# A two-layer decoder on one core: order of the expert stage's products, masks and second biases

## The chip, the core and the metric

The kernel runs on one core of a Trainium2 chip. Time is device microseconds of one execution of the whole program, lower is better. The core has TensorE (matrix products into PSUM), VectorE (DVE), ScalarE (ACT), GpSimd (POOL) and SyncE (SP) for transfers; they run beside each other and wait for each other by semaphores. PE is TensorE's row of products, PEld its row of weight loads. A product of 32-bit floats is recorded as two passes, each with a load of its own.

## The reference

Four sequences of 512 tokens of width 128 go through two post-norm layers; each layer is self-attention, cross-attention with a context of 154 rows, and a feed-forward part, each followed by x = layernorm(x + part). The change touches the feed-forward part of layer 0, where each token goes to one of 32 experts:

```python
logits = x_flat @ router_w.T + router_b
routed_idx = jnp.argmax(logits, axis=-1)

def expert_mlp(w1, b1, w2, b2):
    h = jax.nn.relu(x_flat @ w1 + b1)
    return jax.nn.relu(h @ w2 + b2)
y_all = jax.vmap(expert_mlp)(weights1, bias1, weights2, bias2)
out_flat = y_all[routed_idx, jnp.arange(n)]
```

Each expert has 32 hidden values.

## The kernel before

The four sequences run as two turns of a loop (TURNS) with two sequences side by side, the streams s = 0 and 1 (`both`). Each stream has four PSUM banks, `bank(s, 0)` to `bank(s, 3)`, of 128 x 512 f32. All orders are written out by hand, one instruction stream per engine; TensorE's is the list at the end of its block. `mm` (line 520) is the helper that records every product, so L520 in a row is a product of any stage; rows of the trace are told apart by the tiles.

The expert stage works on all 32 experts at once. The 1024 hidden values are eight chunks (EC = 8) of 128 (four experts each). For each chunk c and stream s:

- `hidden_product(c, s)`: w1 of four experts (128 active rows, f32; tile c_w) times the turned tokens xT, 512 columns, into `bank(s, c % 3)`. From c = 3 on it waits for the relu of c − 3, which read this bank. The two products of c = 0 and 1 come earlier, beside the choice of the expert.
- `hidden_mask(c, s)`: adds −1e30 to hidden values of experts that the token did not choose: sel_b (32 active rows, bf16) times the one-hot rows less one (`ohm`). It signals `c_h`. The first one waits for VectorE's `ohm` (line 1531).
- relu with the first bias from PSUM into `hid[s]` in SBUF: ScalarE (line 1187, signal `c_ha`) for even c, VectorE (line 1535, signal `c_hv`) for odd c.

`out_c(s)` then waits for all relus of its stream (four `c_ha` and four `c_hv`) and forms the output sums in `bank(s, 3)`: for each of four token tiles (NT = 4, 128 tokens each) eight products of 128 active rows (hid times w2) and one product of 32 active rows (one-hot rows `ohT` times the second bias b2; tile c_b). Tiles written to PSUM are PS in a row, `hid`, `ohT` and `ohm` lie in arena_q. When out_c has signalled `branch`, VectorE takes the residual (line 1374, with the outer relu), the statistics (lines 1357, 1361) and, after GpSimd's inverse deviation (lines 451, 453), the normalised rows x_tm (line 1367). VectorE also adds the biases of the next cross-attention's context there (lines 1581 to 1592), which TensorE's `e_context(s)` formed right behind out_c(s). `turn_rows(6, s)` (line 541) is TensorE's next reader of x_tm.

Of the kernel before, what the change touches and what calls it, by code (L numbers as in the profile page):

```python
# [29 lines left out]
P = 128  # L30
NT = S // P
# [16 lines left out]
E, EH = 32, 32  # L48
EC = E * EH // P
# [67 lines left out]
def build(nc, io, out):  # L117
    with ExitStack() as ctx:
        def sb(name, shape, dt=F32):
            return ctx.enter_context(nc.sbuf_tensor(name, shape, dt))  # L120
# [44 lines left out]
        w2 = sb("c_w2", [P, EC, P])  # L165
        b2 = sb("c_b2", [E, P])
# [27 lines left out]
        def view(arena, at, *shape):  # L194

            n = int(np.prod(shape))
            v = arena[:, at:at + n]
            if len(shape) == 2:
                v = v.rearrange("p (a b) -> p a b", b=shape[1])
            if len(shape) == 3:  # L200
                v = v.rearrange("p (a b c) -> p a b c", b=shape[1], c=shape[2])
            return v
# [41 lines left out]
        ohT = [view(a, 512, S) for a in arena_q]  # L244
        ohm = [a[:, 1024:1024 + S // 2].bitcast(BF16) for a in arena_q]
        hid = [view(a, 1280, EC, S) for a in arena_q]
# [39 lines left out]
        def bank(s, i, n=1):  # L286
            return PS[s][:, i * BANK:(i + n) * BANK]
# [204 lines left out]
        def _(pe):  # L492
# [14 lines left out]
            for c in range(FC):  # L507
                mm = pe.transpose(bank(0, 2)[:, c * P:(c + 1) * P], wp_t[:, c, :], ident)
# [9 lines left out]
            with pe.Fori(0, TURNS) as turn:  # L518
                def mm(out_, lhsT, rhs, start=True, stop=True):
                    return pe.matmul(out_, lhsT, rhs, start=start, stop=stop, skip_group_check=True)  # L520
# [254 lines left out]
                def turn_onehot(s):  # L775
                    pe.wait_ge(c_oh[s].sem, c_oh[s].at(turn, 1))
                    for t in range(NT):
                        m = pe.transpose(bank(s, 2)[0:E, t * P:(t + 1) * P], oh[s][:, t, :], ident)
                    m.then_inc(c_ot[s].sem, 1)

                def hidden_product(c, s):
                    if c == 0:
                        pe.wait_ge(s_wC, 16 * 4)
                    if c >= 3:
                        relu_done = (c_ha, c_hv)[(c - 3) % 2][s]
                        pe.wait_ge(relu_done.sem, relu_done.at(turn, (c - 3) // 2 + 1))
                    mm(bank(s, c % 3), w1[:, 4 * c:4 * c + 4, :].rearrange("p e h -> p (e h)"), xT[s][:, W:], stop=False)

                def hidden_mask(c, s):

                    if c == 0:
                        pe.wait_ge(c_ov[s].sem, c_ov[s].at(turn, 1))
                    mm(bank(s, c % 3), selb[:, c, :], ohm[s][0:E, :], start=False).then_inc(c_h[s].sem, 1)

                def out_c(s):
                    pe.wait_ge(c_ha[s].sem, c_ha[s].at(turn, 4))
                    pe.wait_ge(c_hv[s].sem, c_hv[s].at(turn, 4))
                    for t in range(NT):
                        cols = slice(t * P, (t + 1) * P)
                        for c in range(EC):  # L800
                            mm(bank(s, 3)[:, cols], hid[s][:, c, cols], w2[:, c, :], start=c == 0, stop=False)
                        m = mm(bank(s, 3)[:, cols], ohT[s][0:E, cols], b2[:], start=False)
                    m.then_inc(branch[s].sem, 1)


# [33 lines left out]
                def e_context(s):  # L839

                    pe.wait_ge(s_wE, 16 * 5)
                    mm(bank(s, 1)[:, 0:SC], ew_kv[:, 0:P], cT[s][:])
                    mm(bank(s, 0)[:, 0:P], cT[s][:, 0:P], ew_kv[:, P:2 * P])
                    mm(bank(s, 0)[:, P:2 * P], cTr[s].rearrange("p h j -> p (h j)"),
                       ew_kv[:, P:2 * P]).then_inc(e_kv[s].sem, 1)
# [109 lines left out]
                both = range(STREAMS)  # L955
# [38 lines left out]
                for k in range(2 * XU + 3):  # L994
                    u, s, v, o = k // 2, k % 2, (k - 1) // 2, (k - 1) % 2
# [25 lines left out]
                for s in both:  # L1021
                    turn_onehot(s)
                for c in range(EC):
                    for s in both:
                        if c >= 2:
                            hidden_product(c, s)
                        hidden_mask(c, s)
                for s in both:
                    out_c(s)
                    e_context(s)  # L1030
# [735 lines left out]
```

## Time and profile before

| | |
|---|---|
| runs | 1054.51, 1047.24, 1056.44 us |
| median | 1054.51 us |
| profiled execution | 1055.26 us |
| its span | 1053.4 us |
| mean granted clock of TensorE | 0.913 of full |
| TensorE busy | 917.1 us (87%) |
| VectorE, ScalarE, GpSimd busy | 615.1, 393.7, 77.9 us |

The span is the profiled execution from its first to its last instruction on the core, the execution's own time lies 1.9 us over it. The two turns of the loop take the expert stage at about 334.8 to 384.6 us and 847.2 to 898.3 us of the span. TensorE's clock is granted at one of two levels, 1.00 (2.4 GHz) or 0.50 (1.2 GHz) of full; a value between them is a mean over a stretch.

### The profile page before, as it was taken

The numbers are of one execution on the slowest core, as the hardware profiler recorded it, in microseconds if no ns is written. First come the engines' busy times: TensorE is split into PE (matmuls) and PEld (weight loads), VectorE is DVE, ScalarE is ACT, GpSimd is POOL, SyncE is SP. The second block draws the span as 40 slices with busy tenths as digits, with TensorE's granted clock in tenths as the row PEclk, the third lists the DMA queues.
The fourth block names the chain that finished last, engine by engine and source line by source line (L and its number), as shares of the span: only waits on it lengthen the run. The fifth ranks groups of instructions, "written<-read, shape, count | busy, mean of one in ns | idle before, by whom it ended". The sixth has DMA issues, their size and how long they took to land.

```text
span 1053.4 us, 24249 instructions
## 1 busy us (share of the span) xinstructions
PE 917.1 (87%) x10215; PEld 626.2 (59%) x10215; DVE 615.1 (58%) x1335; ACT 393.7 (37%) x726; POOL 77.9 (7%) x167
## 2 busy tenths in 40 slices
PE   3979888999998996789879797899999989678995
PEld 2654635777777475258556454377777746453764
DVE  4696934656654346743567887456656453748245
ACT  2642224555551213043345331365555320310532
POOL 2021200000000010000121111000000000000011
PEclk9995989999999999679789898999999989975989
DMA  8000000000000000000010000000000000000000
GB/s 218 4 4 1 1 1 1 2 1 2 1 2 2 1 1 1 1 2 4 1 49 4 2 2 1 0 2 1 2 1 1 2 0 1 1 1 1 4 2 21
DMA packets 14565, 9.06 MB, mean 9 GB/s; under 512 B 5817, under 2 KB 13782, under 8 KB 14454
## 3 DMA queue, kind: packets, MB, share of 16 engines
q1 hardware_dynamic: 14006, 7.40, 2.7%
q8 instruction: 84, 1.38, 0.6%
q14 instruction: 27, 0.22, 0.1%
q10 hardware_dynamic: 256, 0.05, 0.0%
q0 software_dynamic: 192, 0.01, 0.0%
HBM read 6.41 MB, written 1.05 MB: 7 GB/s over the span
## 4 chain that ended last, share of the span: by engine, by line
PE 73%; DVE 16%; ACT 5%; issue 4%; DMA 1%; POOL 1%; SPq 0%; DVEq 0%; ACTq 0%; POOLq 0%
PE PS L520 59%; PE PS L734 10%; DVE mx L1598 2%; PE PS L606 2%; ACT arena_q L1223 1%; DVE bn L1357 1%; DVE mx L1414 1%; DVE arena_w L1419 1%; ACT arena_w L1134 1%; DVE x_tm L1367 1%; PE PS L541 1%; ACT arena_q L1072 1%; DMA arena_w<-in_table_sel 1%; POOL rstd L453 1%; ACT arena_q L1217 1%
## 5 line engine op out<-in xcount | busy, mean ns | idle before, releaser
L520 PE MATMUL PS<-arena_q 128*32 128x64 f32 (+7 forms) x3136 | 234.3, 362 | 19.2 <-ACT arena_q L1072 5.6
L520 PEld LDWEIGHTS PS<-arena_q 128*32 128x32 f32 (+3 forms) x3136 | 131.8, 152 | 81.9 <-issue 29.6
L1072 ACT ACTIVATE arena_w<-PS 128x512 f32<-128x512 f32 x180 | 107.9, 600 | 145.7 <-PE PS L734 126.7
L520 PE MATMUL PS<-arena_w,arena_q 128*64 128x128 f32 (+3 forms) x3200 | 156.1, 263 | 2.1 <-ACT arena_w L1171 1.2
L520 PEld LDWEIGHTS PS<-arena_w,arena_q 128*64 128x64 f32 (+3 forms) x3200 | 118.7, 124 | 43.2 <-issue 39.7
L1484 DVE TENSOR_REDUCE mx<-PS 128x2 f32<-128x1332 f32 x64 | 98.9, 1546 | 70.1 <-PE PS L520 70.1
L734 PE MATMUL PS<-table,arena_w 128*128 128x128 f32 (+1 forms) x768 | 113.6, 284 | 5.8 <-ACT arena_w L1072 5.8
L1171 ACT ACTIVATE arena_w<-PS,nb 128x666 f32<-128x666 f32 x128 | 104.1, 814 | 6.2 <-DVE nb L1486 3.9
L734 PEld LDWEIGHTS PS<-table,arena_w 128*128 128x128 f32 (+1 forms) x768 | 82.6, 143 | 29.6 <-issue 16.1
L1072 ACT ACTIVATE arena_q<-PS 128x512 f32<-128x512 f32 (+6 forms) x60 | 40.8, 709 | 148.8 <-PE PS L520 141.7
L451 POOL TENSOR_TENSOR veps<-mv,epsilon 128x4 f32<-128x4 f32 x36 | 7.2, 200 | 814.4 <-DVE mv L1361 792.4
L1134 ACT ACTIVATE arena_w<-arena_w 128x512 f32<-128x512 f32 x48 | 30.3, 630 | 89.6 <-DVE arena_w L1419 89.6
L1072 ACT ACTIVATE xT<-PS 128x512 f32<-128x512 f32 x20 | 12.0, 598 | 136.7 <-PE PS L541 127.5
L1493 DVE COPY arena_w<-PS 128x512 f32<-128x512 f32 x64 | 44.3, 692 | 22.5 <-PE PS L734 22.5
L1598 DVE TENSOR_REDUCE mx<-PS 128x8 f32<-128x1232 f32 x32 | 44.5, 1436 | 11.8 <-PE PS L520 11.8
L1414 DVE TENSOR_REDUCE mx<-PS 128x8 f32<-128x512 f32 x48 | 33.0, 687 | 30.7 <-PE PS L520 30.3
L1614 DVE RECIPROCAL arena_q<-PS 128x128 f32<-128x128 f32 x16 | 15.3, 958 | 56.9 <-PE PS L520 56.9
L606 PE MATMUL PS<-table,arena_w 128*128 128x128 f32 x192 | 36.1, 317 | 14.2 <-ACT arena_w L1134 13.5
L1374 DVE SCALAR_TENSOR_TENSOR y<-PS,x_tm 128x512 f32<-128x512 f32 x20 | 13.8, 690 | 51.6 <-PE PS L520 51.4
L606 PEld LDWEIGHTS PS<-table,arena_w 128*128 128x128 f32 x192 | 23.0, 156 | 31.0 <-ACT arena_w L1134 19.9
L1498 DVE COPY arena_q<-PS 128x128 f32<-128x128 f32 x64 | 18.6, 290 | 38.2 <-PE PS L520 38.2
L1223 ACT ACTIVATE arena_q<-PS 128x1024 f32<-128x1024 f32 x32 | 30.2, 1034 | 25.0 <-PE PS L520 25.0
(249 smaller groups left out, 1279.2 us busy)
## 6 DMA issues: line engine op xcount, KB each, us to landing
x_tm<-in_x SPq DMA_DIRECT2D x4, 256.0 KB, 5.4
c_w<-in_L_ffn_weights SPq DMA_DIRECT2D x2, 512.0 KB, 6.8
out_x<-result SPq DMA_DIRECT2D x4, 256.0 KB, 2.5
table<-in_table SPq DMA_DIRECT2D x1, 834.0 KB, 4.6
arena_w<-in_table SPq DMA_DIRECT2D x1, 576.0 KB, 7.3
b_wkv<-in_L_xattn_Wkv SPq DMA_DIRECT2D x1, 512.0 KB, 6.8
c_tm<-in_ctx SPq DMA_DIRECT2D x4, 77.0 KB
arena_w<-in_L_ffn_W_fc SPq DMA_DIRECT2D x1, 256.0 KB, 5.2
```

The lines of the kernel that those rows point to most:

```text
L520: return pe.matmul(out_, lhsT, rhs, start=start, stop=stop, skip_group_check=True)
L606: m = pe.transpose(bank(s, 1)[:, j * P:(j + 1) * P], sc[s][:, v % 2, j * P:(j + 1) * P], ident)
L734: m = pe.transpose(bank(s, 3)[0:n, j * P:(j + 1) * P], xp[s][:, h, at:at + n], ident)
L1072: return act.activation(dst, src, ACT.Copy)
L1134: act.activation(sc[s][:, v % 2, :], sc[s][:, v % 2, :], ACT.Exp, scale=HD ** -0.5).then_inc(r_exp[s].sem, 1)
L1171: act.activation(xp[s][:, h, :], PS[s][:, h * NK:(h + 1) * NK], ACT.Exp, scale=XD ** -0.5, bias=nb[s][:, j:j + 1], accum_out=sums[s][:, j: ...
L1223: act.activation(eP[s][:, 2 * half:2 * half + 2].rearrange("p g h q -> p (g h q)"), bank(s, 2 * half, 2), ACT.Exp, scale=HD ** -0.5).then_ ...
L1414: m = dve.tensor_reduce(mx[s][:, 0:8], scores, AX, ALU.max)
L1484: own(s, dve.tensor_reduce(mx[s][:, pair], PS[s][:, 0:2 * NK].rearrange("p (h j) -> p h j", h=2), AX, ALU.max))
L1493: dve.tensor_copy(xPT[s][:, 8:12, :].rearrange("p c q -> p (c q)"), bank(s, 3)).then_inc(x_eb[s].sem, 1)
L1498: dve.tensor_copy(xo[s][:, hp, t * P:(t + 1) * P], bank(s, 2)[:, 0:P]).then_inc(x_po[s].sem, 1)
L1598: dve.tensor_reduce(to, scores.rearrange("p g (j n) -> p g j n", j=2), AX, ALU.max).then_inc(e_mx[s].sem, 1)
```

## The change

The expert stage on TensorE is reordered, and the second biases move. For each c from 2 on, both streams' products now come first and then both masks, where product and mask of one stream were followed by product and mask of the other. The bias products (`biases_c`, new) of all four token tiles stand in one row per stream, right after the masks of c = 0; the first of them opens the sums of bank 3. The products in `out_c` add to what stands there, and the last of each tile closes it. The number of products of each kind is the same; no other engine's instructions are touched.

```diff
+                def biases_c(s):
+                    for t in range(NT):
+                        cols = slice(t * P, (t + 1) * P)
+                        mm(bank(s, 3)[:, cols], ohT[s][0:E, cols], b2[:], start=t == 0, stop=False)
+
                 def out_c(s):
                     pe.wait_ge(c_ha[s].sem, c_ha[s].at(turn, 4))
                     pe.wait_ge(c_hv[s].sem, c_hv[s].at(turn, 4))
                     for t in range(NT):
                         cols = slice(t * P, (t + 1) * P)
                         for c in range(EC):
-                            mm(bank(s, 3)[:, cols], hid[s][:, c, cols], w2[:, c, :], start=c == 0, stop=False)
-                        m = mm(bank(s, 3)[:, cols], ohT[s][0:E, cols], b2[:], start=False)
+                            m = mm(bank(s, 3)[:, cols], hid[s][:, c, cols], w2[:, c, :], start=False, stop=c == EC - 1)
                     m.then_inc(branch[s].sem, 1)
...
                 for c in range(EC):
+                    if c >= 2:
+                        for s in both:
+                            hidden_product(c, s)
                     for s in both:
-                        if c >= 2:
-                            hidden_product(c, s)
                         hidden_mask(c, s)
+                    if c == 0:
+                        for s in both:
+                            biases_c(s)
```

In TensorE's order of instructions, the place where the hidden part begins reads like this before. sel_b is the mask, xT,c_w the hidden product; the streams alternate, and x4 are the masks of c = 0 and 1 of both.

```order
L520 MATMUL PS<-arena_q,sel_b 128x512 x4
L520 MATMUL PS<-xT,c_w 128x512
L520 MATMUL PS<-arena_q,sel_b 128x512
L520 MATMUL PS<-xT,c_w 128x512
L520 MATMUL PS<-arena_q,sel_b 128x512
L520 MATMUL PS<-xT,c_w 128x512
```

And so after the change, from the same place; c_b is the second bias.

```order
L520 MATMUL PS<-arena_q,sel_b 128x512 x2
L520 MATMUL PS<-c_b,arena_q 128x128 x8
L520 MATMUL PS<-arena_q,sel_b 128x512 x2
L520 MATMUL PS<-xT,c_w 128x512 x2
L520 MATMUL PS<-arena_q,sel_b 128x512 x2
L520 MATMUL PS<-xT,c_w 128x512 x2
```

Eight bias products have come between the masks of c = 0 and of c = 1, and products and masks stand in twos.

The second place is the output sums of the first stream (TensorE, up to the context products), before:

```order
L520 MATMUL PS<-c_w,arena_q 128x128 x8
L520 MATMUL PS<-c_b,arena_q 128x128
L520 MATMUL PS<-c_w,arena_q 128x128 x8
L520 MATMUL PS<-c_b,arena_q 128x128
L520 MATMUL PS<-c_w,arena_q 128x128 x8
L520 MATMUL PS<-c_b,arena_q 128x128
L520 MATMUL PS<-c_w,arena_q 128x128 x8
L520 MATMUL PS<-c_b,arena_q 128x128
L520 MATMUL PS<-cT,e_wkv 128x154
```

After:

```order
L520 MATMUL PS<-xT,c_w 128x512 x2
L520 MATMUL PS<-arena_q,sel_b 128x512 x2
L802 REGISTER_ALU
L520 MATMUL PS<-c_w,arena_q 128x128 x32
L520 MATMUL PS<-cT,e_wkv 128x154
```

The four bias products have left the row, and what stands ahead of the sums are the last two masks side by side; the register row belongs to the wait.

## Rows read from the trace of the kernel before

**Rows 1.** Page, part 4: the chain that ended last, by engine and by line.
```profile
PE 73%; DVE 16%; ACT 5%; issue 4%; DMA 1%; POOL 1%; SPq 0%; DVEq 0%; ACTq 0%; POOLq 0%
```
**Rows 2.** Chain of waits, 325 to 420 us: start us, length us, what.
```profile
346.72 0.05 issue
346.76 38.07 PE PS L520 x195
```
**Rows 3.** TensorE by stretch: length, busy (instructions), granted clock, DMA; hidden and output parts.
```profile
346.20:363.98 17.78, 17.60 (x40) 1.00 0.00 0
363.98:384.56 20.58, 20.58 (x157) 1.00 0.01 2
877.67:898.25 20.58, 20.58 (x157) 1.00 0.01 2
```
**Rows 4.** Timeline, TensorE's weight loads: start us, length us, what, [idle before].
```profile
338.48 0.34 PEld L520 LDWEIGHTS PS<-xT,c_w 128*128 128x128 f32 x1 [0.52 <-issue]
339.34 0.34 PEld L520 LDWEIGHTS PS<-xT,c_w 128*128 128x128 f32 x1 [0.52 <-issue]
...
343.27 0.19 PEld L520 LDWEIGHTS PS<-xT,c_w 128*128 128x128 f32 x1 [0.24 <-issue]
343.70 0.19 PEld L520 LDWEIGHTS PS<-xT,c_w 128*128 128x128 f32 x1 [0.24 <-issue]
...
346.76 0.32 PEld L520 LDWEIGHTS PS<-arena_q,sel_b 32*128 32x128 bf16 x3 [0.39 <-DVE arena_q L1531]
347.51 0.30 PEld L520 LDWEIGHTS PS<-xT,c_w 128*128 128x128 f32 x2 [0.42 <-issue]
348.56 0.09 PEld L520 LDWEIGHTS PS<-arena_q,sel_b 32*128 32x128 bf16 x1 [0.76 <-issue]
348.88 0.30 PEld L520 LDWEIGHTS PS<-xT,c_w 128*128 128x128 f32 x2 [0.23 <-issue]
```
**Rows 5.** Timeline, TensorE's products in the attention stage: f32, then a bf16 mask.
```profile
60.22 0.66 PE L606 MATMUL PS<-table,arena_w 128*128 128x128 f32 x4
60.72 0.38 PE L520 MATMUL PS<-winmask_b,winq_b 128*128 128x512 bf16 x1
```
**Rows 6.** Timeline, end of the hidden part: stream 0's last mask, its relu, the sums.
```profile
362.30 0.09 PEld L520 LDWEIGHTS PS<-arena_q,sel_b 32*128 32x128 bf16 x1 [0.76 <-issue]
...
362.72 0.75 DVE L1535 TENSOR_SCALAR arena_q<-PS,vec 128x512 f32<-128x512 f32 x1 [3.37 <-PE PS L520]
...
363.99 1.86 PEld L520 LDWEIGHTS PS<-c_w,arena_q 128*128 128x128 f32 x16 [0.23 <-issue]
```
**Rows 7.** Timeline, weight loads of the output sums of stream 0.
```profile
365.97 0.29 PEld L520 LDWEIGHTS PS<-c_b,arena_q 32*128 32x128 f32 x2
366.38 1.86 PEld L520 LDWEIGHTS PS<-c_w,arena_q 128*128 128x128 f32 x16
...
373.57 0.30 PEld L520 LDWEIGHTS PS<-cT,e_wkv 128*128 128x128 f32 x2
```
**Rows 8.** Timeline from 329.5 us, a run of one shape; groups by form, mean ns.
```profile
329.26 4.52 PE L520 MATMUL PS<-b_wo,arena_q 128*128 128x128 f32 x39
...
L520 PE MATMUL PS<-b_wo,arena_q 128*128 128x128 f32 x128 | 14.8, 277 | 0.0
```
**Rows 9.** Timeline behind stream 0's sums: residual, x_tm, context, TensorE's next reader.
```profile
373.68 0.69 DVE L1374 SCALAR_TENSOR_TENSOR y<-PS,x_tm 128x512 f32<-128x512 f32 x1 [8.83 <-PE PS L520]
...
377.09 1.23 DVE L1367 TENSOR_SCALAR x_tm<-y,mv,rstd 128x128 f32<-128x128 f32 x4 [0.81 <-POOL rstd L453]
...
379.56 0.28 DVE L1592 TENSOR_TENSOR arena_q<-arena_q,table 128x128 f32<-128x128 f32 x1
...
384.67 0.60 PE L541 MATMUL PS<-table,x_tm 128*128 128x128 f32 x4
```
**Rows 10.** All engines by stretch, from this stage's residual to the turn's last, both turns.
```profile
383.96:535.30 151.34, 120.69 (x1574) 84.46 (x1574) 83.58 (x206) 45.87 (x66) 10.41 (x19) 0.82 0.01 4
897.66:1045.53 147.87, 119.19 (x1574) 83.14 (x1574) 83.49 (x206) 44.47 (x65) 10.56 (x19) 0.82 0.01 3
```

## The prediction

> **What bounds the kernel now.** I read the page first. The chain of work that ended last is 73% TensorE [rows 1], so the question is what TensorE does in the expert stage and whether anybody waits there. The chain of waits over this stage answers it: after the second stream's one-hot rows are ready at 346.72 us, 38.07 us pass in one piece of TensorE work, with no other engine in it [rows 2]. Busy time by stretch says the same: 17.60 of 17.78 us in the hidden part and 20.58 of 20.58 us in the output part, at the full granted clock (1.00, the 2.4 GHz level), and the second turn repeats the output part to 0.01 us [rows 3]. So each microsecond that TensorE saves here moves everything behind it, unless a wait appears in its place.
>
> Busy is not the same as streaming. The weight loads show where the time inside goes. Two passes of a 128-row product run 0.43 us apart, and the next load is issued under the pass before (343.27 and 343.70 [rows 4]). Three masks in a row, 32 rows each, and the turn to the product take 0.75 us (346.76 to 347.51). But where a 32-row mask follows a 128-row product, its load starts 1.05 us after the product's, not 0.86 (347.51 to 348.56), and the next product's load starts 0.32 us after the mask's (348.56 to 348.88). I read this as a price for each switch between 128 and 32 active rows: TensorE lets the last pass drain, then loads with nothing streaming. A change of data type alone shows no such price: the bf16 mask of the attention stage begins 0.11 us after the last of four f32 passes, both with 128 rows (the last begins at 60.22 + 0.66 − 0.27 = 60.61, the mask at 60.72 [rows 5]).
>
> **Products and masks.** Nothing is added or removed, 12 products and 12 masks per turn (c = 2 to 7) are only paired. Before, one product and its mask take (363.99 − 347.51) / 12 = 1.373 us [rows 4, 6], a pair 2.75. After, a pair is made of four pieces: a product with its switch to the mask, 1.05; the second product's two passes in line with it, 0.86; one further mask; and the last mask with the turn back to a product, 0.32. Three masks took 0.75, so a further mask is (0.75 − 0.32) / 2 = 0.22. The sum is 1.05 + 0.86 + 0.22 + 0.32 = 2.45 us. That saves 0.30 per c and 1.8 us for six of them. No new wait comes with it: a product of c needs the relu of c − 3, which stays more than two groups (4.9 us) behind, and a relu takes 0.75 us [rows 6]; that cover is gone only if a relu were over 3 us late.
>
> **Biases out of the output sums.** Before, a token tile is 16 passes of 128 rows (8 products, two passes each) and one bias (two passes of 32 rows). Three tiles and the turn into the context work take 373.57 − 366.38 = 7.19 us, 2.397 each [rows 7]. A run of 39 passes of the same shape without a switch lasts 4.52 us, one pass by itself 0.277 [rows 8], so passes follow each other in (4.52 − 0.28) / 38 = 0.112 us. Sixteen are 1.79 us; the rest, 0.61 us, is the bias and two switches. Eight tiles a turn: 4.9 us leave this part.
>
> **Biases as one row.** The same 16 passes now stand between the masks of c = 0 and c = 1. Their cost is not in the trace in this form. Lower bound: passes at 0.11 with no switch, since masks and biases both use 32 rows, 1.7 us. Upper bound of the passes: 0.41 us for a bias as it stands now (365.97 to 366.38 [rows 7]) times eight, 3.3 us; plus a gap of 0.2 us at each end if the turn from bf16 to f32 did cost something, 0.4. I take 1.8: two bias passes load one beside the other already (two loads in 0.29 us, each some 0.18), and rows 5 speak against a price for the data type. What waits behind them: the masks of c = 1 and so VectorE's relus of c = 1 come 1.8 us later, and their reader is the product of c = 4, two pairs (4.9 us) further on; nobody else waits. VectorE and ScalarE are idle there.
>
> The Trainium skill (TensorE: Matmul & The Clock Gate, Part 3: Packing small matmuls) says that a weight load overlaps running matmuls only where its row group differs. By that, a row of biases in one and the same row group would show all its loads, and the block would cost the upper bound. The trace disagrees for 128-row passes: they are 0.112 us apart [rows 8] although each has a load of its own. For rows of 32 the masks' three loads begin within 0.32 us, which also disagrees, but they are bf16.
>
> **The new wait.** The output sums of stream 0 need the last relu of stream 0. Before, a whole product and mask of stream 1 stood between. Now only one mask does. The mask's load starts at 362.30, VectorE's relu at 362.72 and lasts 0.75 [rows 6]; from VectorE's end to TensorE another 0.05 [rows 2]. That is 1.22 us after the mask, where TensorE would be free after 0.22 + 0.32 = 0.54. So 0.68 us of idle time per turn. Stream 1's relu ends 0.75 us later and has 7 us of cover.
>
> **Behind the stage.** Stream 0's sums end, then VectorE works from 373.68 to 379.84 on its residual, statistics and context, with x_tm ready at 378.32; TensorE asks for x_tm at 384.67 [rows 9]. TensorE's work in between shrinks by 2.4 us, so 6.3 us of cover become 3.9, and VectorE's tail of 6.2 us still ends before stream 1's residual, some 7.9 us later. If that cover were gone the loss would be the part over it; 1.7 us are left. The rest of the turn keeps its order and its distances.
>
> **Sum.** Per turn −1.8 − 4.9 + 1.8 + 0.7 = −4.2 us; two turns −8.4. The profiled execution took 1055.26 us (span 1053.4), 0.75 over the median of the runs. 1055.26 − 8.4 = 1046.9. By the skill's rule alone, the sum would be 3 us higher.
>
> **Rivals.** (a) *The loads in the bias row show.* Block 3.3 instead of 1.8, twice: 1050. For it: no run of 32-row f32 passes of this kind exists. Against: the two loads of one bias overlap now. 0.06.
> (b) *The price belongs to each small matmul, not to the switch.* Then pairing and grouping save nothing, and the two new waits remain: 1055.3 + 1.4 = 1056.7, slower than before, with 0.4 per turn at the block's ends 1057.5. It decides if a second mask in a pair costs 0.5 us, not 0.22. The three masks in 0.75 us speak against it. 0.04.
> (c) *The granted clock decides.* The same work from the residual of this stage to the last of the turn took 151.34 us in one turn and 147.87 in the other [rows 10], and the plain runs spread from 1047.24 to 1056.44. Shifting the work changes which part of it meets the half level. Gains of 2.5 us or more on top end at 1044 or below, typically 1041: 0.28. Giving back 5 us or more, about 1054: 0.07.
> (d) *The stage itself falls to the half level (1.2 GHz) after the new wait.* Product loads are then 0.86 us apart (338.48 to 339.34) and not 0.43 [rows 4], so every microsecond of work costs one more. The two output sums, 14.2 us a turn, would add 28 us: about 1075. It cancels the gain once 8.4 us of the present work meet that level, and it is over 1% slower from 19 us on. Against it: 0.39 us of waiting for VectorE stand before the second mask (346.76 [rows 4]), and the 38 us behind it are at the full level all the same [rows 3]. 0.05.
> Forecast (the terms hold, the clock shares out as before, 1044 to 1052): 0.50.
>
> **The numbers.** Predicted 1046.9. About 1% is what a measurement here can tell from no change, and the forecast is 0.7 to 0.8% faster; so faster by over 1% is case (c) upward, 0.28; within 1% are the forecast, (a), (b) and the clock giving back, 0.67; slower 0.05. The range 1040 to 1053 leaves out (b), (d), half of the giving back, and some 0.07 of the fast side. By the bounds of the block alone the sum lies between 1046.7 (1.7 us) and 1050.7 (3.7 us).
>
> **What would show it.** In the hidden part of the profile after: loads of two products 0.43 us apart, masks 0.22 apart, a pair every 2.45 us; the stretch from the first product after the block to the sums 14.7 + 0.7 us. The bias block: 16 passes within 1.8 us, no idle between it and the masks. Idle time of 0.7 us before the first output product, put down to VectorE's relu. Sixty-four passes in 7.1 us for each stream, without a gap. The 38.07 us in one piece become about 33.9. The forecast is wrong if the bias passes are 0.2 us apart, if the pair of masks takes over 0.5 us, if the wait is over 1.5 us, or if TensorE's granted clock in this stage is under 1.00.

## The result, and the profile after

| | before | after |
|---|---|---|
| median of 20 runs each | 1054.66 us | 1049.1 us |
| lowest to highest | 1047.01 to 1063.9 us | 1036.6 to 1056.58 us |
| ratio of times, 95% interval | | 0.9913, 0.989 to 0.9936 |
| profiled execution, span | 1055.26, 1053.4 us | 1043.33, 1041.5 us |
| TensorE busy | 917.1 us | 901.1 us |

The change makes the kernel 0.9% faster by this ratio. The ratio leaves out as slow what lies over 1.5% above the fastest execution of the same kernel, four of the 20 with the change and one before, and so shows more gain than all 20 do: their medians are 5.6 us apart, their means 7.6 us (3.1 either way). Both kernels scatter over 17 to 20 us; the forecast was a gain of 8.4 us within that scatter. The two profiled executions lie 11.9 us apart, so 3.5 us of their difference are not in the sum and have to be found.

The chain of waits over the stage, after (start us, length us, what), answers to [rows 2]:

```profile
345.06 17.08 PE PS L520 x54
...
362.16 0.76 DVE arena_q L1543
...
362.97 15.97 PE PS L520 x140
378.94 0.45 PE PS L541 x4
```

The single piece of 38.07 us has become 33.88 us, from 345.06 to the transposes at 378.94, and it is now in two pieces with VectorE's relu between them (line 1543, which was line 1535). This length, from the wait for the second mask to the transposes of x_tm, is the stretch by which the experiments below are read. The chain of before has the same piece end with the transposes at 384.83.

TensorE's weight loads, timeline of after, for [rows 4]:

```profile
345.06 0.09 PEld L520 LDWEIGHTS PS<-arena_q,sel_b 32*128 32x128 bf16 x1 [0.39 <-DVE arena_q L1539]
345.06 1.97 PEld L520 LDWEIGHTS PS<-c_b,arena_q 32*128 32x128 f32 x16
346.96 0.20 PEld L520 LDWEIGHTS PS<-arena_q,sel_b 32*128 32x128 bf16 x2
347.59 0.30 PEld L520 LDWEIGHTS PS<-xT,c_w 128*128 128x128 f32 x2 [0.42 <-issue]
...
349.50 0.11 PEld L520 LDWEIGHTS PS<-arena_q,sel_b 32*128 32x128 bf16 x2 [0.76 <-issue]
350.04 0.30 PEld L520 LDWEIGHTS PS<-xT,c_w 128*128 128x128 f32 x2 [0.42 <-issue]
```

The sixteen bias passes show no gap: their first load is issued with the mask before them (345.06) and the next mask's load under the last of them (346.96). From the second mask to the first product behind the masks it is 347.59 − 345.06 = 2.53 us, where it was 0.75, so the row adds 1.78 us. A pair of products and masks takes 350.04 − 347.59 = 2.45 us, of which its two masks and the turn back to a product take 350.04 − 349.50 = 0.54. The end of the hidden part and the output sums, for [rows 6, 7]:

```profile
361.74 0.11 PEld L520 LDWEIGHTS PS<-arena_q,sel_b 32*128 32x128 bf16 x2 [0.76 <-issue]
362.96 7.22 PEld L520 LDWEIGHTS PS<-c_w,arena_q 128*128 128x128 f32 x64 [1.12 <-DVE arena_q L1543]
370.11 0.30 PEld L520 LDWEIGHTS PS<-cT,e_wkv 128*128 128x128 f32 x2
```

Sixty-four loads, 7.15 us from the first to the context's; and 1.22 us between the last masks and the sums (361.74 to 362.96), where 0.54 would do. Behind the stage, for [rows 9], x_tm of stream 0, the end of VectorE's work for it, and the residual of stream 1:

```profile
373.84 1.38 DVE L1375 TENSOR_SCALAR x_tm<-y,mv,rstd 128x128 f32<-128x128 f32 x4 [0.81 <-POOL rstd L453]
...
376.45 0.28 DVE L1600 TENSOR_TENSOR arena_q<-arena_q,table 128x128 f32<-128x128 f32 x1
...
378.27 0.69 DVE L1382 SCALAR_TENSOR_TENSOR y<-PS,x_tm 128x512 f32<-128x512 f32 x1 [1.54 <-PE PS L520]
```

VectorE has 1.54 us to spare before stream 1's residual, and x_tm is ready at 375.22, 3.6 us before it is read.

Where the rest of the 11.9 us comes from is seen when the span is cut at the same points of the program in both kernels (start of the residual at line 1374 or 1382, and the transposes behind the stage). The stretches are length, then busy times, then the granted clock. Before, the stage of the first turn from the residual ahead of it, the stretch between the turns, and the stage of the second turn:

```profile
330.24:384.67 54.43, 51.23 (x269) 32.71 (x268) 22.32 (x72) 7.65 (x12) 4.53 (x9) 0.97 0.00 1
...
535.30:637.72 102.42, 89.41 (x1666) 57.82 (x1667) 82.42 (x162) 42.47 (x78) 16.76 (x38) 0.90 0.04 11
...
842.62:898.36 55.74, 52.55 (x268) 33.45 (x267) 22.46 (x72) 7.65 (x12) 4.38 (x9) 0.94 0.00 1
```

After, the same three:

```profile
328.51:378.78 50.27, 46.44 (x269) 31.47 (x267) 22.01 (x72) 7.33 (x12) 4.39 (x9) 0.97 0.00 0
...
527.52:633.99 106.47, 91.70 (x1650) 59.84 (x1667) 82.54 (x163) 42.59 (x78) 16.79 (x38) 0.86 0.04 11
...
838.52:887.52 49.00, 44.96 (x268) 30.69 (x267) 22.01 (x72) 7.32 (x12) 4.39 (x9) 1.00 0.00 0
```

In the first turn the stage is 4.16 us shorter at the same mean clock. In the second it is 6.74 us shorter, 4.19 of them by the stretch of the chain and the other 2.5 because the work ahead of it did not meet the half level (0.94 before, 1.00 after). Against that, the stretch between the turns is 4.05 us longer at a lower mean clock (0.86 for 0.90), without any change in its instructions. The other stretches bring the sum to −11.9. So 8.4 us are the change, by the chain of both turns. The 3.5 us left lie in work whose instructions are the same. The execution with the change had about 7.7 us less at the half level (184.3 and 176.6 us, from span and mean clock); at the 0.36 us of span for each, found below over all executions, that is 2.8 of the 3.5.

### The profile page after: what moved, and what is told of

Its sections match the earlier page's. It is cut to its first block, busy times and chain, and to the rows that moved or that the text cites. A ratio compares the mean times of both kernels' runs of the same rounds, so it can differ in the third digit from the quotient of the medians.

```text
span 1041.5 us, 24217 instructions
## 1 busy us (share of the span) xinstructions
PE 901.1 (87%) x10183; PEld 621.8 (60%) x10215; DVE 615.6 (59%) x1335; ACT 393.1 (38%) x726; POOL 77.8 (7%) x167
## 3 DMA queue, kind: packets, MB, share of 16 engines
HBM read 6.41 MB, written 1.05 MB: 7 GB/s over the span
## 4 chain that ended last, share of the span: by engine, by line
PE 71%; DVE 17%; ACT 5%; issue 4%; DMA 1%; POOL 1%; SPq 0%; DVEq 0%; ACTq 0%; POOLq 0%
PE PS L520 58%; PE PS L734 10%; DVE mx L1606 2%; PE PS L606 2%; ACT arena_q L1231 1%; DVE bn L1365 1%; DVE mx L1422 1%; DVE arena_w L1427 1%; DVE x_tm L1375 1%; DVE arena_q L1438 1%; ACT arena_w L1142 1%; DVE arena_q L1443 1%; POOL rstd L453 1%; DMA arena_w<-in_table_sel 1%; ACT arena_q L1080 1%
## 5 line engine op out<-in xcount | busy, mean ns | idle before, releaser
L520 PE MATMUL PS<-arena_q 128*32 128x64 f32 (+7 forms) x3136 | 238.0, 367 | 21.1 <-ACT arena_q L1080 5.1
L1606 DVE TENSOR_REDUCE mx<-PS 128x8 f32<-128x1232 f32 x32 | 45.2, 1438 | 10.8 <-PE PS L520 10.2
L606 PE MATMUL PS<-table,arena_w 128*128 128x128 f32 x192 | 37.0, 324 | 12.1 <-ACT arena_w L1142 11.3
```

The lines of the kernel that those rows point to most:

```text
L606: m = pe.transpose(bank(s, 1)[:, j * P:(j + 1) * P], sc[s][:, v % 2, j * P:(j + 1) * P], ident)
L1606: dve.tensor_reduce(to, scores.rearrange("p g (j n) -> p g j n", j=2), AX, ALU.max).then_inc(e_mx[s].sem, 1)
```

## The experiments

All numbers of the stretch are from the chain of waits of the first turn unless said otherwise: from the second mask's start to the transposes of x_tm, 38.07 us before and 33.88 with the change. The expectations count to the first transpose itself, 0.16 us less (37.91 and 33.72).

**Pairing alone.** Against the kernel before:

```diff
                 for c in range(EC):
+                    if c >= 2:
+                        for s in both:
+                            hidden_product(c, s)
                     for s in both:
-                        if c >= 2:
-                            hidden_product(c, s)
                         hidden_mask(c, s)
```

> Only the pairing of products and masks; the second biases stay in the output sums. The stretch from the second mask of c = 0 to the transposes of x_tm was 37.91 us per turn before and 33.72 with the whole change. Theory (a price for each switch of active rows, and a wait of 0.68 us for the last relu): 37.91 - 6 x 0.29 + 0.68 = 36.85 us per turn, whole run 2.1 us faster than before. Rival (pairing brings its gain only together with the moved biases): 37.9 + 0.7 = 38.6 us per turn, 1.4 us slower. A third theory, that the order does something outside this stage, would show as a whole-run gain well above 2 us while the stretch says 1.1 per turn.

```profile
341.67 15.29 PE PS L520 x38
...
356.99 0.76 DVE arena_q L1536
...
357.80 20.84 PE PS L520 x156
378.64 0.45 PE PS L541 x4
```

36.97 us (36.81 in the expectation's count, 36.85 expected). The wait for the relu is there without the moved biases, so it belongs to the pairing. Whole run: ratio 0.9964 (0.9931 to 0.9997), 3.8 us with some 3.5 either way, where 2.1 were expected. The rival, that pairing gains only with the biases, is out.

**The row of biases alone.** Against the change, product and mask of a stream alternate again:

```diff
                 for c in range(EC):
-                    if c >= 2:
-                        for s in both:
-                            hidden_product(c, s)
                     for s in both:
+                        if c >= 2:
+                            hidden_product(c, s)
                         hidden_mask(c, s)
                     if c == 0:
```

> Only the biases moved into one row behind the masks of c = 0; product and mask of each stream alternate as before. Theory: 4.86 us of biases and switches leave each turn's sums, 1.79 us come in, no wait for the last relu: 37.91 - 3.07 = 34.84 us per turn, whole run 6.1 us faster. Rival (bias passes dearer where the masks do not stand in twos, or the relu wait there all the same): 35.5 us or more. With the pairing alone the two should add up to the whole change, 2.1 + 6.1 = 8.2 us in the stretches; if the clock alone explains the rest, the whole-run times scatter around that by some us either way.

```profile
344.88 34.99 PE PS L520 x195
```

34.99 us in the first turn, one piece, no wait (34.83 in the expectation's count, 34.84 expected). The gains of the two parts are 1.10 and 3.08 us, together 4.18; the whole change has 4.19. So far the sum holds to 0.01 us. The whole run does not follow: ratio 0.9944 (0.9894 to 0.9994), and the medians over all runs are 1056.42 against 1057.02 us, next to nothing. The second turn of the profile shows one thing that takes the gain away. Its piece is longer:

```profile
858.89 39.74 PE PS L520 x195
```

Busy time of TensorE by stretch, with the granted clock:

```profile
843.95:857.60 13.65, 12.96 (x36) 0.50 0.00 0
857.60:861.02 3.42, 2.68 (x20) 1.00 0.00 0
861.02:871.26 10.24, 10.24 (x14) 0.50 0.00 0
```

The clock rises to the full level 0.5 us before the first mask, and 3.4 us later, when the hidden products have begun, it falls to the half level for 10.24 us. That costs 4.75 us (39.74 − 34.99), more than the row saves in a turn. More of this below.

**The row behind the last masks.** Against the change:

```diff
-                    if c == 0:
+                    if c == EC - 1:
                         for s in both:
                             biases_c(s)
```

> The whole change, but the row of biases stands behind the masks of c = 7, ahead of the output sums, so its 1.79 us cover the wait of 0.68 us for the last relu. Theory: idle time before the first output product gone, 33.72 - 0.68 = 33.04 us per turn, whole run 1.4 us faster than the change and 9.8 us faster than before. Rival (the wait is not VectorE's relu but a fixed price of going from masks to sums): 33.7 us per turn, no gain over the change.

```profile
344.25 33.19 PE PS L520 x195
```

33.19 us in one piece: the wait is gone from the chain (33.03 in the expectation's count, 33.04 expected). The rival, a fixed price between masks and sums, is out. Whole run: ratio 0.9895 (0.9848 to 0.9942), median 1043.87 us.

**The last pair apart.** Against the change:

```diff
                 for c in range(EC):
-                    if c >= 2:
+                    if 2 <= c < EC - 1:
                         for s in both:
                             hidden_product(c, s)
                     for s in both:
+                        if c == EC - 1:
+                            hidden_product(c, s)
                         hidden_mask(c, s)
```

> The whole change, but for c = 7 product and mask of stream 0 come before product and mask of stream 1, as before the change. Theory: one pairing less (+0.29 us) and the relu wait hidden by stream 1's product (-0.68 us): 33.33 us per turn. Rival (the wait does not depend on what stands between): 34.0 us per turn.

```profile
344.87 35.14 PE PS L520 x195
```

35.14 us, not 33.5, and neither theory had that. The wait is gone, but here too the half level came into the stage, in both turns; the first:

```profile
329.93:343.58 13.65, 12.96 (x36) 0.50 0.00 0
343.58:347.00 3.42, 2.68 (x20) 1.00 0.00 0
347.00:350.41 3.41, 3.41 (x6) 0.50 0.00 0
```

3.41 us at the half level in full streaming are 1.7 us lost. 35.14 less these is 33.4, as expected, so the term holds; the time does not.

**The biases in both waits.** Against the change, stream 0's row ahead of all masks, stream 1's behind them:

```diff
+                pe.wait_ge(c_oa[0].sem, c_oa[0].at(turn, 1))
+                biases_c(0)
                 for c in range(EC):
...
-                    if c == 0:
-                        for s in both:
-                            biases_c(s)
+                biases_c(1)
```

> Products and masks paired; stream 0's four biases ahead of the very first mask, where TensorE waits for VectorE's rows less one, and stream 1's four behind the masks of c = 7, under the wait for the last relu. Measured from the last one-hot transpose to the transposes of x_tm (39.39 us before, 35.20 with the change). Theory: the first four biases cost 0.2 us there instead of 0.9, the last four 0.9 where 0.7 were idle: 39.39 - 1.74 - 4.86 + 0.19 + 0.88 = 33.9 us per turn, whole run 11.1 us faster than before, 2.7 faster than the change. Rival (TensorE's wait for the first masks is passed on to the masks of stream 1 and the relus): 34.6 us or more, no better than the row at the end alone.

Here the stretch starts earlier, so it is read from the end of the one-hot transposes, 345.17 in the chain of before (39.66 us) and 343.47 in that of the change (35.47 us). Chain of this kernel:

```profile
338.74 0.45 PE PS L778 x4
...
339.85 33.49 PE PS L520 x196
373.35 0.45 PE PS L541 x4
```

34.16 us: 5.50 less than before, with 5.5 expected. VectorE is out of the chain of this stage. Whole run: ratio 0.9866 (0.9823 to 0.991), median 1040.09 us.

**A bias product of 128 rows.** Against the kernel before:

```diff
-                        m = mm(bank(s, 3)[:, cols], ohT[s][0:E, cols], b2[:], start=False)
+                        m = mm(bank(s, 3)[:, cols], hid[s][:, 0, cols], w2[:, 0, :], start=False)
```

> The kernel before, with the bias product of each token tile replaced by a ninth product of 128 active rows (first chunk of the hidden values times its w2), in the same place, so the second biases are left out and the first chunk counts twice. Theory (the price is the switch between 128 and 32 active rows): a tile is 18 passes of 0.112 = 2.01 us instead of 2.40; 37.91 - 8 x 0.38 = 34.9 us per turn. Rival (a price for any product that ends a group or reads other tiles): 2.3 to 2.4 us a tile, 37.5 us or more.

```profile
343.08 34.99 PE PS L520 x195
```

The weight loads of stream 0's output sums, up to the context:

```profile
360.31 8.11 PEld L520 LDWEIGHTS PS<-c_w,arena_q 128*128 128x128 f32 x72 [0.23 <-issue]
368.34 0.30 PEld L520 LDWEIGHTS PS<-cT,e_wkv 128*128 128x128 f32 x2
```

The stretch is 34.99 us, though every product stands where it stood, and a token tile takes (368.34 − 360.31) / 4 = 2.01 us. The ninth product costs two passes and nothing else, so a price for any product that ends a group is out. This product also reads the same tiles as its neighbours, so a price for a change of tiles is left standing here; the next run takes that up.

**A mask product of 128 rows.** Against the kernel before:

```diff
-                    mm(bank(s, c % 3), selb[:, c, :], ohm[s][0:E, :], start=False).then_inc(c_h[s].sem, 1)
+                    mm(bank(s, c % 3), identb[:], latmask[:, c % NT, :].unsqueeze(1).to_broadcast([P, 8, NL]),
+                       start=False).then_inc(c_h[s].sem, 1)
```

> The kernel before, with each mask product replaced by a bf16 product of 128 active rows and 512 columns from constants (the identity times the latents' mask), in the same place and order, so the choice of the expert is left out. Theory (the switch of active rows costs, not the change from f32 to bf16): product and mask follow each other every 0.86 + 0.22 = 1.08 us instead of 1.37; twelve of them a turn. Rival (the change of type costs): 1.37 us stays. Third possibility, half the price: 1.2 us, if only the way from bf16 back to f32 costs, which no row so far shows.

Weight loads:

```profile
346.07 0.41 PEld L520 LDWEIGHTS PS<-xT,c_w 128*128 128x128 f32 x2 [0.33 <-issue]
346.71 0.10 PEld L520 LDWEIGHTS PS<-latmask_b,ident_b 128*128 128x128 bf16 x1 [0.24 <-issue]
347.14 0.41 PEld L520 LDWEIGHTS PS<-xT,c_w 128*128 128x128 f32 x2 [0.33 <-issue]
```

Product and mask follow every 1.07 us, not 1.37, in the old alternating order. The chain's piece is 34.32 us. The change of type costs nothing here, there and back together. This mask also reads other tiles than the products beside it, so a price for a change of tiles is out too. What both runs take away is the switch between 32 and 128 active rows, and the price goes with it.

**The change again.**

> The change once more, beside the others of this call. Theory (TensorE's work in the stage is fixed, what differs between executions is how much of the run meets the half level of the clock): 33.72 us per turn where the stage meets no half level, plus half of the time at that level where it does; the whole run scatters between 1037 and 1057 us, and a span against the time at the half level lies on the line of the earlier executions, about 0.36 us per us. Rival (the change makes the stage itself meet the half level more often): half-level time inside the stage in this profile, more in total than before.

```profile
344.09 17.08 PE PS L520 x54
...
377.97 0.45 PE PS L541 x4
```

Again 33.88 us, although this execution's span was 1049.1 us, 7.6 more than that of the first profile of the change. Whole run: ratio 0.9906 (0.9872 to 0.994). No half level fell into the stretch in either profile. In all this execution had more of it (199.7 us for 176.6, from span and mean clock), which at 0.36 us of span for each makes some 8 us, as the theory had it.

**Products and masks in fours.** Against the kernel with the biases in both waits:

```diff
-                for c in range(EC):
-                    if c >= 2:
-                        for s in both:
-                            hidden_product(c, s)
-                    for s in both:
-                        hidden_mask(c, s)
+                for k in range(0, EC, 2):
+                    for c in (k, k + 1):
+                        for s in both:
+                            if c >= 2:
+                                hidden_product(c, s)
+                    for c in (k, k + 1):
+                        for s in both:
+                            hidden_mask(c, s)
```

> As the kernel with the biases in the two waits (33.83 us per turn from the last one-hot transpose to the transposes of x_tm), but products and masks in fours: four products of c and c + 1, then their four masks. Theory (the price belongs to the switch of active rows): three switch pairs less per turn, 3 x 0.29 = 0.87 us, and no new wait, since a product of c = 4 or 6 + 1 needs the relu that starts 0.4 us after its mask and has 2.7 us: 32.96 us per turn, 1.7 us faster than that kernel, about 12.9 us faster than before. Rival (ScalarE's relus, 1.4 us for both streams, now gate the odd product, since only three banks turn): 33.8 us or more, with idle time of TensorE put down to line 1195.

Chain of the second turn, which met no half level in the stretch:

```profile
855.90 0.45 PE PS L778 x4
...
857.02 32.60 PE PS L520 x196
889.62 0.45 PE PS L541 x4
```

33.27 us from 856.35 to 889.62, 0.89 less than with pairs (0.87 expected), and no wait for ScalarE. The ratio is 0.9889 (0.9853 to 0.9925), its interval overlapping that of the pairs; by whole runs the two cannot be told apart.

**The two odd ones again.** The same kernels as the row alone and the last pair apart.

> The kernel with only the bias row moved, once more: its second turn met 10.2 us of the half level inside the stage. Theory (chance of the execution): 36.25 us per turn from the last one-hot transpose to the transposes of x_tm wherever no half level falls in, as in its first turn, and not the same half-level stretch again. Rival (this order draws the half level into the stage): again a stretch of 3 us or more at the half level inside the stage in at least one turn.

> The kernel whose last pair is apart, once more: both its turns met 3.4 us of the half level inside the stage and took 34.98 us from the second mask to the transposes of x_tm. Theory: without half level 33.33 us per turn. Rival (this order draws the half level into the stage): again 3 us or more at the half level inside it in both turns.

In the kernel with the row alone the second turn had 6.82 us at the half level inside the stage, the first none and 34.99 us again. In the one with the last pair apart it came in both turns once more; the first turn:

```profile
326.82:340.47 13.65, 12.96 (x36) 0.50 0.00 0
340.47:343.89 3.42, 2.68 (x20) 1.00 0.00 0
343.89:347.30 3.41, 3.41 (x6) 0.50 0.00 0
```

So chance of one execution, my theory for both, does not hold. In these profiles the half level came into the stage where two things met. One is a stretch of 13.65 us at the half level that ends at the waits ahead of the first masks; it is not tied to one order, kernels with the row elsewhere or without it have it too, though neither kernel before nor change showed it in its profiles. The other is the row of eight small biases (16 passes) right behind the first masks of the two streams. In the ten profiles of reordered kernels that keep the real masks and biases, both things met in six turns, of the kernels with the row alone and with the last pair apart, and all six fell back, for 3.4 to 10.2 us. The long stretch without the whole row there stands in four turns (pairing alone, row last, biases in waits, fours), and none fell back; in the last two, stream 0's half of the row stands there, ahead of the masks. The row without the long stretch stands in six turns, and none did. The row behind the last masks, same start:

```profile
843.42:857.07 13.65, 12.96 (x35) 0.50 0.00 0
857.07:860.48 3.41, 2.67 (x9) 1.00 0.00 0
860.48:891.22 30.74, 30.74 (x190) 1.00 0.00 1
```

The stretch at the full level has the same busy time in both (2.68 and 2.67 us). What TensorE did in it differs: 20 passes, 16 of them of the biases, against 9. The moment of the rise does not tell the two apart either: it comes 0.33 to 0.48 us before the first mask in the six, and 0.38 us before it with the pairing alone, which did not fall back.

**A row of 128-row products in the biases' place.** Against the kernel with the last pair apart:

```diff
-                        mm(bank(s, 3)[:, cols], ohT[s][0:E, cols], b2[:], start=t == 0, stop=False)
+                        mm(bank(s, 3)[:, cols], tokens(s, t), w2[:, 0, :], start=t == 0, stop=False)
```

> The kernel whose last pair is apart, with the row of bias products (32 active rows) replaced by as many products of 128 active rows at the same place, so that the second biases are left out. In both looks at that kernel both turns had 13.7 us at the half level ahead of the stage, full level from the wait for the first masks on, and then 3.4 us at the half level again inside the hidden part, which cost 1.7 us a turn. Theory A (the row of small products behind the wait draws the clock down): where the long half level stands ahead again, no half level follows inside the stage, and the stretch from the last one-hot transpose to the transposes of x_tm is 34.77 us plus two switches, 0.2 to 0.4. Theory B (how the execution falls, or any block at this place): again 3.4 us at the half level inside, 36.8 us. If no long half level stands ahead of the stage, the run tells neither.

```profile
341.89 33.78 PE PS L520 x195
```

Busy time of TensorE by stretch:

```profile
327.07:340.72 13.65, 12.96 (x36) 0.50 0.00 0
340.72:344.13 3.41, 2.67 (x19) 1.00 0.00 0
344.13:347.55 3.42, 3.42 (x11) 1.00 0.00 0
```

The long half level stood ahead in the first turn, and no half level followed. The chain's piece was 33.78 us, where the same order with the real biases had 35.14; without the half level that is 33.4, and the two added switches are the rest (0.35, with 0.2 to 0.4 expected). In the expectation's count, from the last one-hot transpose, it is 34.7 us: nearer to theory A (35.0 to 35.2) than to B (36.8), and under both, since in such a turn the second mask starts 1.11 us after the transposes (340.78 to 341.89) where the other turns have 1.59 (345.17 to 346.76 before). This fits theory A. But it is one turn, the only one of seven with the long half level and a block at this place in which the block has 128 rows, and the second turn had no long half level ahead and tells neither. That the small number of active rows is the cause is my reading and not shown; what exactly the clock answers to stays open.

## Why the prediction was right

**The sum.** Its terms came out as the rows gave them. A pair takes 2.45 us (predicted 2.45). The output sums of a stream take 7.15 us (7.1). The bias row adds 2.53 − 0.75 = 1.78 us, 16 passes of 0.112 (1.8, near the low end of the bound; the upper bound of 3.3 is far off). The wait is 1.22 − 0.54 = 0.68 us (0.68), and the row behind the last masks, which covers it, gained 0.69. Together the 38.07 us in one piece became 33.88 ("about 33.9"). The work behind the stage kept its distance, with 3.6 us of cover for x_tm (3.9) and 1.5 us to spare for VectorE's tail (1.7).

**Rivals (a) and (b)** are out. For (a): loads of 32-row passes are hidden under the passes before, sixteen loads in 1.97 us. For (b): a pair's two masks and the turn back take 0.54 us, as 0.22 + 0.32 say, where the rival had 0.5 for the second mask alone. The Trainium skill's sentence (TensorE: Matmul & The Clock Gate, Part 3: Packing small matmuls), that a load overlaps a running product only where the row group differs, does not hold here as it stands: all sixteen bias passes read the same 32 rows and are 0.112 us apart. (The same section also lets a load go ahead when it targets a background weight buffer, which the prediction left out; no row here shows which buffer a load used.) What costs time is a change in the number of active rows: with 128-row products in the same places of the old order the price was gone.

**The whole-run time.** From the ratio, 0.9913 × 1054.66 gives 1045.5 us and a gain of 9.2 us (6.7 to 11.6); the medians of all runs give 5.6. The forecast of 8.4 lies between. A finer estimate uses that every execution lists span and mean clock. The time at the half level is 2 × (1 − clock) × span, and over the 132 executions that list them (52 of the kernel before, 80 of the others) lines with one common slope, one line for each kernel, were fitted by least squares: 0.36 us of span for a us at the half level, 1.7 us of scatter around them. The distance of a kernel's line from that of before, with two standard errors:

| kernel | executions | stretch × 2, us | at equal half level, us |
|---|---|---|---|
| the change | 20 | −8.4 | −7.9 ± 0.9 |
| the change again | 8 | −8.4 | −8.4 ± 1.3 |
| pairing alone | 12 | −2.2 | −1.0 ± 1.1 |
| row of biases alone | 12 | −6.2 | −4.6 ± 1.1 |
| row behind the last masks | 6 | −9.8 | −9.0 ± 1.5 |
| biases in both waits | 6 | −11.0 | −11.1 ± 1.5 |
| in fours | 10 | −12.8 | −12.1 ± 1.2 |

For five of the seven, work saved in the stretch is time saved in the run within the interval. The two single parts fall short, by 1.2 and 1.6 us, just over their intervals. For the row alone a reason is at hand: its half level falls into TensorE's densest part, where a us of it costs about 0.5 us of span (4.75 us for 10.24, 1.7 for 3.41) and not the mean 0.36. That this is the whole of the difference was not shown, and for the pairing alone the cause is open.

The last column takes out what an order may do to the amount of half level itself. The mean time at the half level was 189.6 ± 3.8 us before, 188.0 ± 6.6 and 183.4 ± 6.4 with the change, 179.9 ± 4.3 with the pairing alone and 199.1 ± 10.3 with the row alone. For the change no difference is shown; the row alone may have met more of it.

**Rival (c), the clock,** was right as a description: some 3 us of the profiled execution's gain are its doing, and single runs differ by ten and more. The ratio of 0.9913 stayed short of 1%, though its interval does not.

**Rival (d)** named a real thing with the wrong trigger. I had the half level enter the stage after the new wait for the relu. It never did so there, in any kernel with that wait. It did so where the row of small biases stands behind the wait for the first masks and a long half level ended there, and it cost 1.7 us for 3.41 us at the half level. Both profiles of the row alone had it in their second turn. The change carries the same row in the same place; its two profiles were free of it, and of the long half level ahead, and whether some of its longer runs, at mean clocks of 0.900 to 0.906, had it is open.

What the prediction did not have is that the price of the moved row can depend on the clock. It put the row at 1.8 us, and in streaming that is what it adds. In two other kernels with the row at this place the half level that followed cost 1.7 to 4.75 us more in a turn, in one of them more than the 3.08 us that the row saves. In the change itself this was not seen, so the forecast stood; that it met no such turn in its profiles may be luck.

## What to carry to other kernels

In this kernel products with few active rows are cheapest together. Count the switches between 128 and 32 active rows in TensorE's order, measured here at about 0.15 us each around a bf16 mask ((1.37 − 1.07) / 2) and 0.2 us around an f32 bias ((2.40 − 2.01) / 2), and sort the order so that there are few. Fours took 0.89 us less per turn than pairs in the stretch, though whole runs do not tell them apart. The best places for the biases were inside waits that were there already, ahead of the first mask and behind the last ones; no profile with them there met the half level behind the first masks. When a pairing brings the last producer close to its reader, put independent work between them, here the biases: same instructions, 0.69 us less per turn. And when single executions scatter by more than the gain, read a stretch of the trace at the full clock level, and compare whole runs at equal time at the half level.

## What the runs showed of the hardware that was not expected

- A switch of active rows costs time, 0.19 us from a 128-row product to a 32-row mask (1.05 − 0.86) and 0.10 us back (0.32 − 0.22). A change between f32 and bf16 with 128 rows throughout does not (1.07 us for product and mask, which is 0.86 for two passes and 0.21 for one).
- Two executions of the change give stretches equal to 0.01 us (33.88 and 33.88) while their spans differ by 7.6 us. The difference lies outside the stretch, and the longer one had 23 us more at the half level.
- A row of 16 passes with 32 active rows at the full level (2.68 us busy of 3.42) was followed by the half level in six of six turns that had a long half level ahead of it. With the long half level ahead but a block of 128 rows there (one turn, 2.67 of 3.41) or without the whole row there (four turns) it was not. The cause is not shown.
